# The convolution's taps read the projection from PSUM

### What is the reference?

```python
x = jnp.einsum('ed,bld->bel', in_proj_w, hidden_states)
xp = jnp.pad(x, ((0, 0), (0, 0), (DC - 1, 0)))          # DC = 4 taps
xc = jax.lax.conv_general_dilated(xp, conv_w[:, None, :], window_strides=(1,), padding='VALID',
                                  dimension_numbers=('NCH', 'OIH', 'NCH'), feature_group_count=DI)
u = jax.nn.silu(xc + conv_b[None, :, None])
x_dbl = jnp.einsum('ke,bel->bkl', x_proj_w, u)
...
xs = (delta, Bm, Cm, u)                                   # along time
_, ys = jax.lax.scan(step, state0, xs)                    # state = state*exp(d*A) + d*u*B; y = state . C
y = (ys + D[None, :, None] * u) * jax.nn.silu(z)
```

### What does the change do?

A projection round now gives one group of 128 channels instead of two, so a half batch has four rounds. It computes 259 columns, the three before the half included; the context tile has three columns of zeros ahead of its first step for that. The copy into `xin` and the copies through `edge` go. The taps, the first on ScalarE and three on VectorE, read the PSUM bank at four offsets, and the last of them frees the bank. u has a buffer of its own. The three taps of VectorE in a round follow one another with a wait between them. The written orders of all engines are new. Cut to its core:

```diff
-        ctx_sb = sb("ctx_sb", [P, KC, SEQ])
+        ctx_sb = sb("ctx_sb", [P, KC, SEQ + TAPS - 1])
-        xin = sb("xin", [P, KD, T + 4])
-        edge = sb("edge", [P, KD, TAPS - 1])
+        u2 = sb("u2", [P, KD, T])[:, :, :]
...
-        u2, qk = xin[:, :, 0:T], tmp1
+        qk = tmp1
...
                     if kind == "xp":
...
-                        for c in range(2):
-                            e = 2 * n + c
-                            for d in range(KC):
-                                last = nc.tensor.matmul(M2[:, c, :], inproj[:, d, e * P:(e + 1) * P],
-                                                        ctx_sb[:, d, half * T:half * T + T], start=(d == 0), stop=(d == KC - 1))
+                        for d in range(KC):
+                            last = nc.tensor.matmul(M[:, 0:T + TAPS - 1], inproj[:, d, n * P:(n + 1) * P],
+                                                    ctx_sb[:, d, half * T:(half + 1) * T + TAPS - 1],
+                                                    start=(d == 0), stop=(d == KC - 1))
                         last.then_inc(misc_ready, 1)
...
-                    if kind == "xp":
-                        if s:
-                            act.wait_ge(du_ready, s)
-                            act.wait_ge(xin_edge, s)
-                            act.wait_ge(acc0_ready, s)
-                        if half == 0:
-                            nc.scalar.activation(edge[:, 2 * n:2 * n + 2, :], M2[:, :, T - TAPS + 1:], ACT.Copy)\
-                                .then_inc(edge_kept, 1)
-                        nc.scalar.activation(xin[:, 2 * n:2 * n + 2, TAPS - 1:TAPS - 1 + T], M2, ACT.Copy)\
-                            .then_inc(misc_free[bank], 1)
-                    elif kind == "conv":
-                        act.wait_ge(xin_edge, s + 1)
-                        round_read(act, "xp", n, s)
+                    if kind == "conv":
+                        round_done(act, "xp", n, s)
...
-                        for e in (2 * n, 2 * n + 1):
-                            last = nc.scalar.activation(delta[s % 2][:, e, :], xin[:, e, 0:T], ACT.Identity,
-                                                        scale=par["conv_w"][:, e * TAPS:e * TAPS + 1],
-                                                        bias=par["conv_b"][:, e:e + 1])
-                        last.then_inc(tap_ready, 1)
+                        bank, M, M2, M4 = misc("xp", n, s)
+                        nc.scalar.activation(delta[s % 2][:, n, :], M[:, 0:T], ACT.Identity,
+                                             scale=par["conv_w"][:, n * TAPS:n * TAPS + 1],
+                                             bias=par["conv_b"][:, n:n + 1]).then_inc(tap_ready, 1)
...
-                    elif kind == "edge":
+                    elif kind == "conv":
+                        dve.wait_ge(tap_ready, KD * s + n + 1)
+                        bank, M, M2, M4 = misc("xp", n, s)
+                        xc = delta[s % 2][:, n, :]
+                        for j in range(1, TAPS):
+                            w = par["conv_w"][:, n * TAPS + j:n * TAPS + j + 1]
+                            ins = nc.vector.scalar_tensor_tensor(xc, M[:, j:j + T], w, xc, ALU.mult, ALU.add)
+                            if j < TAPS - 1:
+                                step(ins)
+                                settle()
+                        ins.then_inc(misc_free[bank], 1)
+                    elif kind == "u":
+                        dve.wait_ge(t_u, s + 1)
                         if s:
                             dve.wait_ge(acc0_ready, s)
                             dve.wait_ge(bdt_read, s)
                             dve.wait_ge(du_ready, s)
```

```diff
     "PE": """
-        xp0/0 xp1/0 bdt/0 dl0/0 bc0/0 dl1/0 xp0/1 bc1/0 bc2/0 bc3/0 xp1/1 bdt/1 bc4/0 ws0/0 dl0/1 ws1/0 dl1/1 bc5/0 bc6/0
+        xp0/0 xp1/0 xp2/0 xp3/0 xp0/1 xp1/1 xp2/1 bdt/0 xp3/1 dl0/0 dl1/0 bc0/0 bc1/0 bc2/0 bdt/1 bc3/0 bc4/0 dl0/1 dl1/1
```

More of the change, by code:

```diff
@@ L49 @@
[L49 to L63, removed]
@@ new lines @@
+        bc14/1 Fu7/0 Fg8/0 Fu8/0 bdt/2 Fg9/0 bc15/1 Fd6/0 Fd7/0 Fu9/0 dl0/2 Fg10/0 Fu10/0 Fd8/0 dl1/2 Fd9/0 bc0/2 Fd10/0
+        xp0/3 y0/1 bc1/2 c0/0 c1/0 y1/1 xa0/0 bc2/2 xa1/0 a0/1 a1/1 bc3/2 at0/1 at1/1 score/1 d0/0 bc4/2 d1/0 bc5/2 Lg0/0
+        h0/1 h1/1 Lu0/0 Lg1/0 bc6/2 Lu1/0 bc7/2 Lg2/0 Lu2/0 xp1/3 xp2/3 Lg3/0 Lu3/0 Ld0/0 Lg4/0 Lu4/0 Lg5/0 Ld1/0 Ld2/0
+        Ld3/0 bc8/2 Lu5/0 Lg6/0 Lu6/0 Ld4/0 Lg7/0 Lu7/0 Lg8/0 Lu8/0 bc9/2 Ld5/0 Lg9/0 Ld6/0 Lu9/0 Ld7/0 Lg10/0 Lu10/0 Fg0/1
+        Ld8/0 bc10/2 bc11/2 Fu0/1 Ld9/0 Fg1/1 Ld10/0 Fu1/1 Fg2/1 bc12/2 xp3/3 Fu2/1 Fd0/1 bc13/2 Fg3/1 Fu3/1 Fg4/1 Fu4/1
@@ new lines @@
+        Fd1/1 bc14/2 Fd2/1 Fg5/1 Fu5/1 Fd3/1 Fg6/1 bc15/2 Fd4/1 Fu6/1 Fd5/1 bdt/3 Fg7/1 dl0/3 Fu7/1 Fg8/1 Fu8/1 dl1/3 Fd6/1
+        Fg9/1 Fu9/1 Fd7/1 y0/2 Fg10/1 Fu10/1 bc0/3 Fd8/1 bc1/3 Fd9/1 bc2/3 y1/2 Fd10/1 q/3 k/3 e0/3 e1/3 c0/1 a0/2 c1/1
+        xa0/1 a1/2 at0/2 score/2 at1/2 xa1/1 bc3/3 t0/3 bc4/3 e2/3 t1/3 h0/2 d0/1 h1/2 d1/1 e3/3 Lg0/1 Lu0/1 t2/3 Lg1/1
+        Lu1/1 bc5/3 t3/3 bc6/3 Lg2/1 Lu2/1 Lg3/1 xp0/4 Lu3/1 bc7/3 Ld0/1 Lg4/1 Lu4/1 Lg5/1 Ld1/1 Lu5/1 xp1/4 Ld2/1 bc8/3
+        Ld3/1 Ld4/1 Lg6/1 Ld5/1 Lu6/1 Lg7/1 Lu7/1 bc9/3 xp2/4 Lg8/1 Lu8/1 Lg9/1 Lu9/1 Ld6/1 Lg10/1 bc10/3 Lu10/1 Ld7/1 Ld8/1
@@ new lines @@
+        Fg0/2 Fu0/2 Ld9/1 Fg1/2 Fu1/2 Fg2/2 bc11/3 bc12/3 Fu2/2 xp3/4 Ld10/1 Fg3/2 Fu3/2 bc13/3 Fg4/2 Fd0/2 Fu4/2 Fd1/2
+        Fd2/2 Fg5/2 Fu5/2 Fd3/2 Fg6/2 Fd4/2 Fu6/2 Fd5/2 Fg7/2 bc14/3 Fu7/2 bc15/3 Fg8/2 bdt/4 Fu8/2 Fd6/2 dl0/4 Fg9/2 Fd7/2
+        Fu9/2 Fd8/2 Fg10/2 Fu10/2 Fd9/2 y0/3 bc0/4 y1/3 bc1/4 Fd10/2 bc2/4 xp0/5 dl1/4 xp1/5 xp2/5 c0/2 c1/2 a0/3 xa0/2 a1/3
+        xa1/2 at0/3 score/3 at1/3 d0/2 d1/2 bc3/4 Lg0/2 h0/3 Lu0/2 h1/3 Lg1/2 Lu1/2 bc4/4 bc5/4 xp3/5 Lg2/2 Lu2/2 bc6/4
+        Lg3/2 Lu3/2 Ld0/2 Lg4/2 Ld1/2 Lu4/2 Lg5/2 Lu5/2 Ld2/2 Lg6/2 Lu6/2 Ld3/2 Lg7/2 Ld4/2 Lu7/2 Ld5/2 Lg8/2 Ld6/2 Lu8/2
@@ new lines @@
+        Lg9/2 Lu9/2 bc7/4 Lg10/2 Lu10/2 bc8/4 Ld7/2 bc9/4 Ld8/2 Fg0/3 Ld9/2 Fu0/3 Fg1/3 Ld10/2 Fu1/3 bc10/4 Fg2/3 Fu2/3
+        Fd0/3 Fd1/3 Fg3/3 Fu3/3 Fg4/3 bc11/4 Fu4/3 bc12/4 Fd2/3 Fg5/3 Fd3/3 Fu5/3 bc13/4 Fg6/3 bdt/5 Fu6/3 Fg7/3 Fd4/3
+        bc14/4 Fu7/3 Fg8/3 Fu8/3 Fd5/3 Fg9/3 bc15/4 Fd6/3 bc0/5 Fu9/3 Fd7/3 Fg10/3 Fu10/3 Fd8/3 Fd9/3 bc1/5 dl0/5 bc2/5
+        dl1/5 Fd10/3 y0/4 y1/4 c0/3 q/5 c1/3 a0/4 a1/4 xa0/3 at0/4 score/4 at1/4 xa1/3 k/5 bc3/5 bc4/5 e0/5 h0/4 d0/3 h1/4
+        d1/3 e1/5 t0/5 Lg0/3 Lu0/3 e2/5 t1/5 Lg1/3 Lu1/3 e3/5 Ld0/3 t2/5 Lg2/3 Lu2/3 Lg3/3 bc5/5 bc6/5 Lu3/3 t3/5 Lg4/3
@@ new lines @@
+        Lg1/4 bc4/6 h0/5 Lu1/4 h1/5 Lg2/4 Ld0/4 Lu2/4 Ld1/4 Lg3/4 Lu3/4 bc5/6 Lg4/4 Lu4/4 Lg5/4 Lu5/4 bc6/6 Ld2/4 Lg6/4
+        Ld3/4 Lu6/4 Ld4/4 bc7/6 Lg7/4 Lu7/4 Lg8/4 Lu8/4 Lg9/4 Ld5/4 Lu9/4 bc8/6 Ld6/4 Lg10/4 Lu10/4 Ld7/4 Fg0/5 bc9/6 Fu0/5
+        Fg1/5 Ld8/4 Fu1/5 bdt/7 bc10/6 Fg2/5 Fu2/5 Ld9/4 dl0/7 bc11/6 Fg3/5 dl1/7 Fu3/5 Ld10/4 Fg4/5 Fu4/5 bc12/6 Fd0/5
+        Fd1/5 Fd2/5 Fg5/5 Fu5/5 Fd3/5 Fg6/5 Fu6/5 Fg7/5 bc13/6 Fd4/5 bc14/6 Fu7/5 Fd5/5 Fg8/5 Fd6/5 q/7 k/7 bc15/6 Fu8/5
+        Fg9/5 Fu9/5 Fd7/5 Fg10/5 Fd8/5 Fu10/5 bc0/7 e0/7 Fd9/5 bc1/7 Fd10/5 bc2/7 e1/7 y0/6 c0/5 c1/5 y1/6 xa0/5 xa1/5 a0/6
@@ new lines @@
+        a1/6 t0/7 at0/6 e2/7 at1/6 d0/5 d1/5 score/6 Lg0/5 t1/7 Lu0/5 e3/7 Lg1/5 Lu1/5 Lg2/5 t2/7 Lu2/5 h0/6 bc3/7 Ld0/5
+        t3/7 h1/6 Lg3/5 Lu3/5 bc4/7 Lg4/5 Ld1/5 Lu4/5 Lg5/5 bc5/7 Lu5/5 Ld2/5 Ld3/5 Lg6/5 bc6/7 Lu6/5 Ld4/5 Lg7/5 bc7/7
+        Lu7/5 Ld5/5 Lg8/5 Lu8/5 Ld6/5 Lg9/5 Lu9/5 Lg10/5 bc8/7 Lu10/5 Ld7/5 Fg0/6 Ld8/5 Fu0/6 bc9/7 Ld9/5 Fg1/6 Fu1/6 Fg2/6
+        bc10/7 Ld10/5 Fu2/6 Fg3/6 Fd0/6 Fu3/6 Fd1/6 Fg4/6 Fu4/6 bc11/7 Fg5/6 bc12/7 Fd2/6 Fu5/6 Fg6/6 Fu6/6 Fd3/6 bc13/7
+        Fg7/6 Fu7/6 Fd4/6 Fg8/6 Fu8/6 Fd5/6 bc14/7 bc15/7 Fg9/6 Fd6/6 Fu9/6 Fg10/6 Fd7/6 Fd8/6 Fu10/6 Fd9/6 Fd10/6 y0/7 y1/7
@@ new lines @@
+        Ld2/7 Lu4/7 Lg5/7 Lu5/7 Ld3/7 Lg6/7 Ld4/7 Lu6/7 Ld5/7 Lg7/7 Lu7/7 Lg8/7 Ld6/7 Lu8/7 Lg9/7 Lu9/7 Lg10/7 Lu10/7 Ld7/7
+        Ld8/7 Ld9/7 Ld10/7""",
+    "ACT": """
+        conv0/0 conv1/0 conv2/0 conv3/0 u/0 conv0/1 conv1/1 conv2/1 conv3/1 bdt/0 dl0/0 zroot/0 dl1/0 bdt2/0 bc0/0 bc1/0
+        sp/0 acc0/0 bc2/0 exp0.0/0 z/0 exp0.1/0 exp1.0/0 u/1 exp1.1/0 exp2.0/0 bdt/1 bc3/0 dl0/1 bc4/0 exp2.1/0 dl1/1
+        exp3.0/0 sp/1 exp3.1/0 bc5/0 abs0/0 wvo0/0 exp4.0/0 wvo1/0 exp4.1/0 abs1/0 bdt2/1 cvt0/0 abs2/0 wvo2/0 abs3/0 cvt1/0
+        q/1 cvt2/0 abs4/0 exp5.0/0 k/1 cvt3/0 bc6/0 wvo3/0 abs5/0 exp5.1/0 abs6/0 cvt4/0 cvt5/0 abs7/0 cvt6/0 abs8/0 cvt7/0
+        exp6.0/0 bc7/0 exp6.1/0 wvo4/0 bc8/0 abs9/0 cvt8/0 exp7.0/0 exp7.1/0 cvt9/0 abs10/0 cvt10/0 abs11/0 exp8.0/0 cvt11/0
+        abs12/0 abs13/0 cvt12/0 abs14/0 bc9/0 exp8.1/0 exp9.0/0 bc10/0 abs15/0 exp9.1/0 abs16/0 cvt13/0 exp10.0/0 abs17/0
+        abs18/0 cvt14/0 cvt15/0 cvt16/0 bc11/0 exp10.1/0 bc12/0 cvt17/0 exp11.0/0 cvt18/0 exp11.1/0 bc13/0 exp12.0/0
+        exp12.1/0 bc14/0 bc15/0 exp13.0/0 exp13.1/0 bc0/1 exp14.0/0 exp14.1/0 exp15.0/0 exp15.1/0 bc1/1 e0/1 t0/1 e1/1 t1/1
```

(55 more changed lines are left out.)

307 lines of the change are left out of this document (106 added, 201 removed).

### What does the profiler show before the change?

How to read it: one execution, slowest core, us unless ns; L and a number is a source line. 1 busy time by engine, 2 the same in 40 slices (tenths; PEclk the granted TensorE clock), 3 DMA queues, 4 the chain that set the end, 5 groups by cost and what they waited for, 6 DMA issues and landing times. The chain is left out here.

```text
span 1377.0 us, 17578 instructions
## 1 busy us (share of the span) xinstructions
PE 1002.6 (73%) x5789; PEld 668.8 (49%) x5789; DVE 1106.8 (80%) x1975; ACT 796.0 (58%) x1712; POOL 749.1 (54%) x451
## 2 busy tenths in 40 slices
...
DMA packets 20415, 44.31 MB, mean 32 GB/s; under 512 B 2090, under 2 KB 3626, under 8 KB 20324
## 3 DMA queue, kind: packets, MB, share of 16 engines
...
## 5 line engine op out<-in xcount | busy, mean ns | idle before, releaser
L1288 POOL TENSOR_TENSOR acc<-acc,dBu 128x1024 f32<-128x1024 f32 x128 | 307.6, 2403 | 177.8 <-DVE dBu L962 164.7
L1281 POOL TENSOR_TENSOR dBu<-du,bcs 128x1024 f32<-128x1024 f32 x128 | 307.3, 2404 | 156.7 <-DVE du L1019 55.2
L797 ACT ACTIVATE DA<-delta,negA 128x256 f32<-128x256 f32 x512 | 222.9, 468 | 75.4 <-DVE dBu L962 67.5
L1294 POOL TENSOR_TENSOR arena<-arena 128x256 f16<-128x256 f32 (+1 forms) x176 | 122.4, 701 | 252.7 <-ACT arena L877 252.4
L962 DVE TENSOR_TENSOR dBu<-DA,bcs 128x512 f32<-128x512 f32 x256 | 177.2, 692 | 27.4 <-DVE DA L957 0.9
L957 DVE TENSOR_TENSOR_SCAN DA<-DA,carry,dBu 128x256 f32<-128x256 f32 x256 | 178.3, 742 | 14.3 <-POOL dBu L1281 10.5
L957 DVE TENSOR_TENSOR_SCAN DA<-DA,dBu 128x256 f32<-128x256 f32 x256 | 162.9, 682 | 11.9 <-POOL dBu L1281 5.8
L1122 DVE SCALAR_TENSOR_TENSOR arena<-arena,GU 128x256 f32<-128x256 f32 (+1 forms) x176 | 73.0, 415 | 86.2 <-ACT arena L871 85.8
L877 ACT ACTIVATE arena<-arena 128x256 f16<-128x256 f32 (+1 forms) x176 | 71.2, 410 | 72.8 <-DVE arena L1126 72.5
L567 PE MATMUL M<-low_rows,sel 96*128 96x256 bf16 x256 | 53.9, 300 | 79.8 <-ACT bcs L805 40.4
L647 PE MATMUL GU<-tT,wg_sb 128*128 128x256 f16 x352 | 97.3, 276 | 10.8 <-DVE arena L1126 5.8
...
## 6 DMA issues: line engine op xcount, KB each, us to landing
...
```

Source lines behind the costliest of these rows:

```text
L797: last = nc.scalar.activation(dA[j][:, i, :], delta[s % 2][:, e, :], ACT.Exp, scale=negA[:, e * DS + n:e * DS + n + 1])
L1281: nc.gpsimd.tensor_tensor(dBu[k % 3][:, :, :], du[:, :, :], b_row, ALU.mult).then_inc(dbu_ready, 1)
L1288: nc.gpsimd.tensor_tensor(acc[:, :, :], acc[:, :, :], dBu[k % 3][:, :, :], ALU.add)\
L1294: nc.gpsimd.tensor_tensor(pl[c % 3][0:m, :], pb[c % 3][0:m, :], ph[c % 3][0:m, :], ALU.subtract)\
```

### How fast was the old version?

| what | value |
|---|---|
| median of three runs | 1381.89 us (1381.23 to 1382.55) |
| profiled execution, its own time | 1379.1 us |
| profiled execution, span | 1377.0 us |
| TensorE matmul, busy | 1002.6 us (73%) |
| VectorE, busy | 1106.8 us (80%) |
| ScalarE, busy | 796.0 us (58%) |
| GpSimd, busy | 749.1 us (54%) |

### What happened to the run time?

Run time stayed within half a per cent, down by 0.43%.

The changed kernel takes 1374.97 us in the median of four runs (1374.17 to 1375.59), the kernel before 1381.56 us beside it: a ratio of 0.9957, 95% interval 0.9941 to 0.9973, so 6.6 us faster. Measured once more later it took 1370.92 us against 1380.40 us, 0.9934 (0.9922 to 0.9946). All times are medians of fast runs; the one slow run on record, 2686.97 us of the changed kernel in the orders of before, is left out.

The account below looks back on a forecast made before the run. VectorE was taken as the full engine from 240 to 1000 us, TensorE after 1180. Some 6 us net off VectorE plus 2 us for u's own buffer, 8 gained, gave 1374 us, between 1360 and 1387.

Parts of the forecast that it names:

- A tap gets shorter when it reads PSUM: VectorE's 96 taps: 0.415 us each reading PSUM against 0.480 from SBUF, 6.2 us saved.
- The waits between taps: VectorE: taps of one round follow one another instead of interleaving two columns; 64 waits at 0.03 us, 2 us lost.
- The edge pieces go: VectorE: four edge pieces vanish, saving 0.7 us at the median, some 2.8 us with the one that took 2.3.
- 6 us less: VectorE, called the fullest engine: net saving of some 6 us from taps and edge pieces, less the waits.
- Of ScalarE's 13 us little arrives: ScalarE, not full: 9.5 us of copies and 3.7 us on first taps go, mostly just shortening projection to u.
- The share of its first taps: ScalarE's 32 first taps: 0.47 us each reading PSUM where they take 0.587, another 3.7 us saved.
- The rival: Banks held some 1.8 us per round; 32 rounds each delay broadcast and scan 0.5 us: 16 lost, 1390 us; slower 0.17.
- the named path: The rival's route: two banks also serve B and C rows, transposes and projection; holding them delays broadcasts, then the scan.
- 259 columns cost nothing that shows: TensorE's projection: 259 columns instead of 256 add about a per cent to 128 matmuls, nothing that shows.
- u in a buffer of its own lets taps move earlier: Next block's convolution starts before old u is read; written orders move taps earlier or spread them, 2 us gained.

### Why the prediction came out near the time, and where its steps missed

The forecast was 1374 us, and the kernel took 1374.97 us. Of the steps that led there most were wrong, and they cancelled: that the number fits is luck.

The main cause that the runs single out is the copies that left ScalarE: put back in the changed kernel as dead work that nobody reads, they took 4.4 of its 9.5 us side by side on one chip (1370.92 us without, 1375.27 us with, 1380.40 us before the change). A separate measurement of the same dead copies, without the changed kernel beside it, left 0.9984 (0.9966 to 1.0002) of the time before, so their share may be larger than that half. The dead copies also hold each bank 0.38 us longer, which was not tested apart.

The other part, 5.1 us, stays with the dead copies in place: what the new orders, u's own buffer and the gone edge pieces bring together. These orders lose their worth when the taps read SBUF. They set the taps beside GpSimd's work, 21.8 of 46.0 us of tap time against 3.7 of 42.0 us before. With the taps reading SBUF copies in the same orders, GpSimd held them: VectorE spent 91.0 us on them instead of 46.0, and the kernel took 1408.9 us; with the taps of two rounds interleaved, as before the change, it took 1414.6 us. The dead copies, nearly the same ScalarE work, cost only 4.4 us, so in the first of these two kernels most of the loss is the taps; that is argued from these numbers. Nor does the change bring anything in the old orders, where the kernel took 1443.6 us.

Point by point:

- *A tap gets shorter when it reads PSUM, 0.480 to 0.415 us, 6.2 us in all.* This step failed. The median is 0.484 us (the mean 0.482 against 0.509, as the few long taps are gone). The price came from an operation of the same shape with a constant factor; a tap takes its factor per partition from SBUF, and on 128x512 that form takes 744 ns where the one with a constant takes 687. What PSUM gives is that the longest tap is 0.486 us instead of 2.567.
- *The waits between taps cost 0.03 us each, 2 us.* Mis-sized, an estimate with no row behind it. The taps' busy time on VectorE rose from 42.0 to 46.0 us, since in-turn taps had overlapped: six in 2.46 us before, three in 1.51 us after. In the kernel before, giving up the interleaving alone cost 6.0 us.
- *The edge pieces go, up to 2.8 us.* They went. Together with the taps they cost VectorE 1.2 us more work (4.0 more for taps, 2.8 less for edge pieces), not 6 us less. That VectorE is 4.4 us less busy in all comes from its other operations, 5.6 us; one of 128x2 on SBUF tensors alone took up to 2328 ns before and at most 163 after. Up to the moment when the last block's gated output is formed VectorE was busy as long as before (1045.2 against 1044.2 us); the 8.8 us won there were idle time.
- *Of ScalarE's 13 us little arrives.* The sum put this term at nothing, and it failed too: with dead copies put back 4.4 us were lost again, though ScalarE was busy only 58% of the span. The share of its first taps was overstated: 559 ns against 587, some 0.9 us instead of 3.7. And ScalarE lost 10.3 us of work that the forecast did not have: 61 table loads instead of 69, as in every kernel with the new orders that was run, while those with the old orders had 69. What these 10.3 us are worth was not tested.
- *The rival: a bank held through four taps pushes the broadcasts and with them the scan back, 1390 us.* In the old orders the changed kernel did end later, and far later, at 1443.6 us; between the moments when the first and the last block's gated outputs are formed VectorE had 2.9 us more work and 60.8 us more time. But the named path is not what grew: VectorE waited 24.0 us ahead of scan steps, 25.2 before the change. It waited longer for the first taps (27.1 us against 9.5) and in the feed-forward chunks (98.4 against 85.8). In the new orders TensorE still waits 59.4 us for taps to free a bank (62.2 in the old), and that kernel ends earlier than before all the same. That the held bank makes the loss is thus not shown.
- *259 columns cost nothing that shows.* Right: the shortest such matmul took 379 ns with 259 columns as with 256, and the middle one 382 against 472.
- *u in a buffer of its own lets taps move earlier, 2 us.* Not settled. Putting the earliest of them back, those of block 1, gave 1377.3 us, 0.9968 (0.9954 to 0.9982) against 0.9957 (0.9941 to 0.9973), no measurable difference, and the 6.2 us lead when the first block's gated output is formed was down to 1.6 us at the last block's.

What the forecast did not have is the end. The changed kernel forms the last block's gated output 8.8 us earlier and ends only 3.8 us earlier in the traces. As they read, TensorE now has too little work left there, 890 matmuls where it had 956: it waits 5.4 and 7.2 us for VectorE, and the granted clock falls to 0.64 from 1215 to 1220 us and to 0.50, the lower level of 1.2 GHz, from 1245 to 1250 us, where before it was busy at 1.00.

Open is how the 5.1 us that stay with the copies put back divide among the orders (with the table loads they save), the own buffer and the edge pieces.
